# First layer's score maxima: from a selecting matmul to two rows of the query stack

## The edit

In the first layer only, `neg_max_t` becomes a tile of 8 partitions (heads) by two halves by two parts. TensorE turns the unsplit maxima; VectorE, in place of ScalarE, takes them from PSUM and splits them. SyncE then copies each part, eight heads by 256 queries, to one row of the query stack (rows 65 and 66), from SBUF to SBUF: two copies for each half of a batch. The key stack already holds ones in these rows, so the product of the stacks over 67 rows in place of 65 adds the maxima, and the selecting matmul is left out. The second layer keeps the selecting matmul.

```diff
@@ -26,7 +26,7 @@
 ROW_PAD = 64
 ROW_MAX = ROW_PAD + 1
 STACK = ROW_MAX + 2
-THROUGH_MEMORY = False
+ROWS_OF_MAXIMA = (0,)
 KV_LOADS = (1 + HM + 1) * 16
 
 E0, K0, H0 = 8, 2, 512
@@ -497,6 +497,7 @@
 
     nc = p.nc
     masked = l == 0
+    in_rows = l in ROWS_OF_MAXIMA
     HH = H // 2
     assert HH == HM
     start = p.top
@@ -504,7 +505,7 @@
     QS = [p.sb(f"q_stack{l}{u}", [STACK, H, S], fp32r) for u in (0, 1)]
     V = [p.sb(f"v{l}{u}", [P, TB, H, HV], fp32) for u in (0, 1)]
     NMAX = [p.sb(f"neg_max{l}{u}", [P, TB, H], fp32) for u in (0, 1)]
-    if THROUGH_MEMORY:
+    if in_rows:
         MT = p.sb(f"neg_max_t{l}", [HH, 2, 2, S], fp32r)
     else:
         NM2 = p.sb(f"neg_max_parts{l}", [P, 2, TB, 2, HH], fp32)
@@ -524,7 +525,6 @@
     ps_o = psum.enter_context(nc.psum_tensor(f"ps_o{l}", [P, TB, 512], fp32))
     ps_m = psum.enter_context(nc.psum_tensor(f"ps_m{l}", [P, 512], fp32))
     ps_y = ps_o[:, 0].rearrange("p (t d) -> p t d", t=TB)
-    md = p.scratch(f"md{l}", [B, 2, 2, HH, S], fp32)
     X = c["x"]
 
     first_set, stacks_set = p.sem(f"first_stacks_set{l}"), p.sem(f"stacks_set{l}")
@@ -534,7 +534,6 @@
     max_turned = p.sem(f"max_turned{l}")
     max_split = p.sem(f"max_split{l}")
     max_copied, maxima_set = p.sem(f"max_copied{l}"), p.sem(f"maxima_set{l}")
-    max_stored = p.sem(f"max_stored{l}")
     max_loaded = [p.sem(f"max_loaded{l}{part}") for part in (0, 1)]
     shifted = p.sem(f"scores_shifted{l}")
     probs_done = p.sem(f"probs_done{l}")
@@ -636,11 +635,9 @@
             def maxima(b, u, part):
 
                 sp.wait_ge(max_split, b * 4 + part * 2 + 2)
-                sp.dma_start(md[bass.ds(b, 1), part].rearrange("o a h t -> h (o a) t"), MT[:, part].bitcast(fp32))\
-                    .then_inc(max_stored, 16)
-                sp.wait_ge(max_stored, b * 32 + part * 16 + 16)
-                sp.dma_start(QS[u][ROW_MAX:STACK, part * HH:(part + 1) * HH].rearrange("a h t -> a (h t)").bitcast(fp32),
-                             md[bass.ds(b, 1), part].rearrange("o a h t -> (o a) (h t)")).then_inc(max_loaded[part], 16)
+                for low in (0, 1):
+                    sp.dma_start(QS[u][ROW_MAX + low:ROW_MAX + low + 1, part * HH:(part + 1) * HH].bitcast(fp32),
+                                 MT[:, part, low].bitcast(fp32)).then_inc(max_loaded[part], 16)
 
             sp.dma_start(R.gate[:], p.dram[f"m{l}_gate_w"]).then_inc(R.gate_loaded, 16)
             sp.wait_ge(first_set, 4)
@@ -649,14 +646,14 @@
             load_v(0, 0)
             sp.wait_ge(stacks_set, 4)
             load(1, 1, 0)
-            if THROUGH_MEMORY:
+            if in_rows:
                 maxima(0, 0, 0)
                 maxima(0, 0, 1)
 
             def batch(b, u):
                 if exists(b, 1):
                     load(b + 1, 1 - u, 1)
-                if THROUGH_MEMORY and exists(b, -1):
+                if in_rows and exists(b, -1):
                     maxima(b, u, 1)
                 if exists(b, 1):
                     load_v(b + 1, 1 - u)
@@ -664,7 +661,7 @@
                     fill(sp, b)
                 if exists(b, 2):
                     load(b + 2, u, 0)
-                if THROUGH_MEMORY and exists(b, 1):
+                if in_rows and exists(b, 1):
                     maxima(b + 1, 1 - u, 0)
             each_batch(sp, batch)
             if fill:
@@ -710,17 +707,18 @@
                 if masked:
                     nc.tensor.matmul(bank[:].rearrange("p t k -> p (t k)"), c["identb"][:],
                                      c["mask_kq"][:].rearrange("p t k -> p (t k)"), start=True, stop=False)
-                nc.tensor.matmul(bank[:], SEL[:, h % HH], MT[:, h // HH].unsqueeze(1).broadcast_to([P, TB, S]),
-                                 start=not masked, stop=False)
-                rows = ROW_PAD + 1
+                if not in_rows:
+                    nc.tensor.matmul(bank[:], SEL[:, h % HH], MT[:, h // HH].unsqueeze(1).broadcast_to([P, TB, S]),
+                                     start=not masked, stop=False)
+                rows = STACK if in_rows else ROW_PAD + 1
                 for kt in range(TB):
                     last = nc.tensor.matmul(bank[:, kt], KS[u][0:rows, h, kt * P:(kt + 1) * P], QS[u][0:rows, h],
-                                            start=False, stop=kt == TB - 1)
+                                            start=in_rows and not masked, stop=not masked and in_rows or kt == TB - 1)
                 last.then_inc(shifted, 1)
 
             def maxima_taken(b, part):
 
-                if THROUGH_MEMORY:
+                if in_rows:
                     pe.wait_ge(max_split, b * 4 + part * 2 + 2)
                 else:
                     pe.wait_ge(max_copied, b * 2 + part + 1)
@@ -776,14 +774,14 @@
             maxima_taken(0, 0)
             turn_maxima(0, 0, 1)
             pe.wait_ge(stacks_set, 4)
-            if not THROUGH_MEMORY:
+            if not in_rows:
                 pe.wait_ge(maxima_set, 2)
 
             def batch(b, u):
                 for h in range(H):
                     if h % HH == 0:
-                        if THROUGH_MEMORY:
-                            pe.wait_ge(max_loaded[h // HH], b * 16 + 16)
+                        if in_rows:
+                            pe.wait_ge(max_loaded[h // HH], b * 32 + 32)
                         else:
                             pe.wait_ge(max_copied, b * 2 + h // HH + 1)
                     shift(b, u, h)
@@ -855,7 +853,7 @@
                 dve.wait_ge(max_turned, b * 2 + part + 1)
                 if exists(b, -1):
 
-                    dve.wait_ge(max_stored, b * 32 + part * 16 - 16)
+                    dve.wait_ge(max_loaded[part], b * 32)
                 rows = ps_m[0:HH, 0:S]
                 nc.vector.tensor_copy(MT[:, part, 0], rows).then_inc(max_split, 1)
                 dve.wait_ge(max_split, b * 4 + part * 2 + 1)
@@ -915,11 +913,11 @@
                 for h in range(H):
                     parts = list(R_CHOOSE.get(h, ())) if exists(b, -2) else []
                     if exists(b, 1):
-                        if THROUGH_MEMORY and h in TURN_MAXIMA:
+                        if in_rows and h in TURN_MAXIMA:
                             split_turned(b + 1, TURN_MAXIMA[h])
                         for n in units(h):
                             reduce(b + 1, 1 - u, n)
-                            if n % HH == HH - 1:
+                            if not in_rows and n % HH == HH - 1:
                                 split_maxima(b + 1, 1 - u, n // HH)
                             if parts:
                                 R.choose(dve, b - 2, parts.pop(0))
@@ -1006,9 +1004,9 @@
                             R.exp(act, b - 2, ps_m)
                     if h == COPY_O and exists(b, -1):
                         copy_o(b - 1)
-                    if exists(b, 1) and h in TURN_MAXIMA:
+                    if not in_rows and exists(b, 1) and h in TURN_MAXIMA:
                         copy_maxima(b + 1, TURN_MAXIMA[h])
-            if not THROUGH_MEMORY:
+            if not in_rows:
                 act.wait_ge(maxima_set, 2)
                 copy_maxima(0, 0)
                 copy_maxima(0, 1)
```

## The program it belongs to

```python
scores = jnp.einsum('bhqd,bhkd->bhqk', q, k) / jnp.sqrt(jnp.float32(D_K))
scores = jnp.where(mask == 0, jnp.float32(-1000000000.0), scores)
probs = jax.nn.softmax(scores, axis=-1)
attn = jnp.einsum('bhqk,bhkd->bhqd', probs, v)
...
x = x + _L0_xattn_ref(_layernorm(x, axis=-1), ctx_1024, ctx_1024, mask_1x1xSxS2_ik0, ...)
x = x + _L0_ffn_ref(_layernorm(x, axis=-1), ...)
x = x + _L1_xattn_ref(_layernorm(x, axis=-1), ctx_1024, ctx_1024, ...)
x = x + _L1_ffn_ref(_layernorm(x, axis=-1), ...)
```

## Where the time went without the edit

| | |
|---|---|
| median of three runs | 1303.76 us (1300.43 to 1306.07) |
| profiled execution, own time | 1306.49 us |
| its span in the trace | 1304.8 us |
| TensorE matmul busy | 982.8 us, 75% |
| VectorE busy | 712.5 us, 55% |
| ScalarE busy | 455.2 us, 35% |
| DMA, mean over the span | 139 GB/s |
| selecting matmul, both layers | 256 matmuls, 135.7 us busy |

### One profiled run, no edit

One profiled execution on the slowest core, in us unless ns is written; L12 is line 12 of the kernel. 1 busy time (PEld: TensorE's weight loads), 2 busy tenths in 40 slices (PEclk: granted clock), 3 DMA queues, 4 the chain that ended last, 5 costly groups with the idle time before them and its releaser, 6 DMA issues. The chain is left out here.

```text
span 1304.8 us, 22622 instructions
## 1 busy us (share of the span) xinstructions
PE 982.8 (75%) x6193; PEld 790.9 (61%) x6194; DVE 712.5 (55%) x2070; ACT 455.2 (35%) x928; POOL 450.4 (35%) x421
## 2 busy tenths in 40 slices
PE   3918999999455999990252999888509999999561
PEld 2816778786343666670241777666308999998561
DVE  3536555654421666655773567787523555554464
ACT  1402444445000444440020444445205555554310
POOL 1062010001170111116718003344445555553776
PEclk9968999999697999996585789999758999999785
DMA  6869677770297122213135656462127766662343
GB/s 204 296 148 185 146 162 173 194 200 33 70 366 266 53 65 64 62 44 90 58 127 81 95 87 122 97 120 74 46 97 240 220 210 204 211 222 80 91 125 117
DMA packets 132462, 180.84 MB, mean 139 GB/s; under 512 B 14960, under 2 KB 112696, under 8 KB 129328
## 3 DMA queue, kind: packets, MB, share of 16 engines
q1 hardware_dynamic: 104464, 137.08, 40.3%
q0 software_dynamic: 9216, 24.93, 6.0%
q10 hardware_dynamic: 18720, 18.10, 4.2%
HBM read 109.00 MB, written 71.30 MB: 138 GB/s over the span
## 5 line engine op out<-in xcount | busy, mean ns | idle before, releaser
L852 DVE TENSOR_REDUCE neg_max<-ps_s 128x2 f32<-128x512 f32 x256 | 171.8, 688 | 144.4 <-PE ps_s L689 142.7
L996 ACT ACTIVATE probs<-ps_p 128x512 f32<-128x512 f32 x256 | 151.8, 597 | 155.3 <-PE ps_p L717 151.0
L689 PE MATMUL ps_s<-k_stack,q_stack 65*128 65x256 f32 x512 | 135.2, 363 | 35.3 <-DMA q_stack<-qd 29.4
L713 PE MATMUL ps_p<-neg_max_t,one_head 128*128 128x512 f32 x256 | 135.7, 530 | 0.2 <-ACT probs L996 0.2
L689 PEld LDWEIGHTS ps_s<-k_stack,q_stack 65*128 65x128 f32 x512 | 98.3, 216 | 45.3 <-issue 28.7
L1197 POOL TENSOR_TENSOR m_rstd<-m_var,minus_half 128x2 f32<-128x2 f32 x16 | 11.4, 713 | 310.0 <-DVE m_var L1191 310.0
L2007 POOL TENSOR_TENSOR m_w_low<-m_w,m_w_high 128x1024 fp32r<-128x1024 f32 x32 | 77.1, 2410 | 107.4 <-ACT m_w_high L2052 107.3
L717 PEld LDWEIGHTS ps_p<-q_stack,k_stack 65*128 65x128 f32 x512 | 100.7, 197 | 15.2
L717 PE MATMUL ps_p<-q_stack,k_stack 65*128 65x256 f32 x512 | 104.5, 286 | 0.0
L1639 ACT ACTIVATE ht<-ps_m0ht,m_ln 128x128 f32<-128x128 f32 x160 | 60.2, 457 | 71.7 <-PE ps_m0ht L1610 71.7
L1692 POOL TENSOR_TENSOR h_rstd<-h_var,minus_half 128x1 f32<-128x1 f32 x40 | 21.7, 542 | 167.6 <-DVE h_var L1671 167.6
(11 more groups left out here) (248 smaller groups left out, 2474.5 us busy)
## 6 DMA issues: line engine op xcount, KB each, us to landing
m_w<-in_m_w SPq DMA_DIRECT2D x96, 256.0 KB, 3.4
k_stack<-kd SPq DMA_DIRECT2D x96, 128.0 KB, 3.7
q_stack<-qd SPq DMA_DIRECT2D x96, 128.0 KB, 5.6
slots_in<-zero_row SPq DMA_DIRECT2D x8, 1280.0 KB, 9.0
kd<-k_parts SPq DMA_DIRECT2D x32, 256.0 KB, 3.2
vd<-v_ones SPq DMA_DIRECT2D x16, 512.0 KB, 4.6
qd<-q_parts SPq DMA_DIRECT2D x32, 256.0 KB, 2.5
v<-vd SPq DMA_DIRECT2D x16, 512.0 KB, 5.3
```

Of the source, the lines that this page charges most:

```text
L689: last = nc.tensor.matmul(bank[:, qt], QS[u][0:ROW_PAD + 1, n, qt * P:(qt + 1) * P], KS[u][0:ROW_PAD + 1, n], start=not masked, stop=not m ...
L713: nc.tensor.matmul(bank[:], SEL[:, h % HH], MT[:, h // HH].unsqueeze(1).broadcast_to([P, TB, S]), start=not masked, stop=False)
L852: nc.vector.tensor_reduce(NMAX[u][:, :, n], ps_s[n % 2][:], AX.X, ALU.max, negate=True).then_inc(reduced, 1)
L996: nc.scalar.activation(PT[:, h % NP], ps_p[h % 2][:], ACT.Exp).then_inc(probs_done, 1)
```

## A guess before measuring

TensorE was the limit, with the DMA queue then holding batches to about 22.5 us: 5.3 us saved in six batches, 9.3 in the last two, 50 together, less about 8 at the start, net 42; predicted 1262 us, range 1236 to 1293.

## Timing with the edit

The edit saved 0.55% of the run time.

| | before | after |
|---|---|---|
| median of nine runs each | 1306.41 us (1300.43 to 1309.54) | 1297.39 us (1294.13 to 1307.27) |
| ratio | | 0.9945, 95% interval 0.9923 to 0.9966 |
| profiled execution, span | 1306.49 us, 1304.8 us | 1303.47 us, 1301.7 us |
| TensorE matmul busy | 982.8 us | 974.9 us |

The kernel became faster by 0.55%, some 7 us by the ratio (the two medians stand 9 us apart), where 42 us were forecast; the time lies above the range. The profiled execution took 1303.47 us, 6 us over the median.

A forecast was written before the change was run, and what follows sets the result against it.

The forecast's parts named there:

- The price: First layer's attention: each selecting matmul takes TensorE 580 ns, so removing 128 of them saves 74 us in all.
- A batch of 18.5 us, if TensorE stayed the limit: Middle of the first layer's attention: 27.8 us a batch less 9.3 us for sixteen selecting matmuls leaves 18.5 us.
- VectorE gets two short splits and is not near its limit: Each first-layer batch: ScalarE loses two small copies, VectorE gets two short splits instead; neither engine is near its limit.
- The DMA queue will not follow: First layer's batches: queue busy 20.6 us a batch, maxima queued behind loads; TensorE waits, making a batch about 22.5 us.
- The start gives back about 8 us: Start of first layer's attention: two exposed copies before the first head and the second batch's late load cost about 8 us.

## Review

### Why the prediction was wrong

The forecast was 1262 us (1236 to 1293); the kernel took 1297.39 us. The direction was right, the size was not. The main cause of the small gain is that the removed matmul was cheap: it held TensorE for 0.23 us, not the 0.58 us that its row shows. More than half of that was lost again (1.48 us a batch kept of 3.71): 1.1 us of each batch to the place of VectorE's new split, which came back when the split was moved, and 1.1 us that is lost even when the matmul is left out with nothing in its place.

- The price: 580 ns for each selecting matmul, 74 us for all 128. This is the step that failed. 580 ns is the length of one record from its start to its modelled end, and the next matmul starts inside it. Issued twice, each selecting matmul added 0.232 us (18.56 us for 80 heads; 32.5 us for the kernel, 1304.41 to 1336.90 us), so 128 of them are worth 30 us. The trace of before could have told: the TensorE groups from 140 to 300 us add up to 278 us of busy time in 160 us. So could its start times: `shift`, with the selecting matmul, takes 0.69 us there, and `score`, the same mask and products without it, 0.47 us. The Trainium skill ("TensorE: Matmul & The Clock Gate", sections "Single matmul latency" and "Back-to-back issue gap") keeps the two apart: by its formulas, an estimate, a bf16 matmul of 512 columns at full clock has a latency of (398 + 512)/2.4 = 379 ns but, by itself, a gap of about 216 ns to the next. The trace agrees with this gap (0.23 us), and its records of 512 columns are 385 to 391 ns for bf16 but 580 ns for the f32 selection; the 131 ns that the second section measured in a stream with weight loads was not seen here.
- A batch of 18.5 us, if TensorE stayed the limit. With 3.7 us off, 24.2 us of 27.9 remain. With the selecting matmul simply left out the batch took 25.35 us, since TensorE, which had no idle time in the middle of the stage before, now has 2.2 us of it in 125 us. Start times show more than this idle time: at three places in a batch (the routing counts, the turn of the attention output, the turn of the second half's maxima) TensorE now goes on 0.13 to 0.15 us behind the VectorE instruction that it depends on, where it had 0.36 to 0.55 us to spare before, and each of these steps is 0.2 to 0.3 us longer than its matmuls ask for. Averaged over five batches that is about 0.75 of the missing 1.1 us a batch; the rest stays open.
- VectorE gets two short splits and is not near its limit. It is not, but the split came in a bad place. The turned maxima stay in the only bank for small products until VectorE, after its routing work of head 14, has read them twice (0.41 us each), and TensorE needs this bank at head 0: 0.75 us a batch on average, 1.7 us in the last batch but one. With the split put back ahead of the turn and the copy back on ScalarE, rows kept, five batches fell from 132.2 to 126.8 us (1.1 us a batch) and the kernel from a ratio of 0.9945 to 0.9868, 1288.07 us.
- The DMA queue will not follow and stretches the batch from 18.5 to 22.5 us. Not so: no wait for a transfer stands among those of TensorE in the middle of the stage, and a batch with the row copies (25.36 us, with the split back ahead of the turn) is as long as one with none (25.35 us). Since TensorE shortened the batch by 1.5 us and not by 9, the queue was never tried at the pace I had reckoned with; whether it would bind at 20 us was not tested.
- The start gives back about 8 us, by two exposed copies and a late load of the second batch. The first exponential comes at 115.0 and 113.7 us in two traces of the changed kernel, at 114.7 and 116.7 us before, so no delay by the copies shows. The late load stopped TensorE for 3.6 us in the trace with the split back ahead of the turn, where the clock was full, and for 0.3 and 0.7 us in the two traces of the changed kernel, where it was at its lower level until about 128 and 129 us. In the kernel before it was at that level until about 109 us in one trace and 119 us in the other. How much of this difference is chance and how much the program's, two traces each do not tell.

The sum, with the stage cut at GpSimd's once-a-batch instruction: 7.4 us gained in five middle batches, the same in both pairs of traces. First and last batches moved between +3.9 and -4.0 us (start +1.6 and -2.5, rest +2.3 and -1.5), where the clock's two levels lie differently in each trace. The measured ratio is worth 7.2 us (1306.41 x 0.0055).

### What to carry to other kernels

Price a matmul by the whole step around it, from the step's start to the next step's start, with it and without it, or by issuing it twice. Neither the length of its record (0.58 us here) nor the distance to the next start (0.42 us) was its price (0.23 us). Where the groups of an engine add up to more than the window, the records overlap. When an engine that never waited gets shorter, expect part of the gain back as waits for neighbours, and look first at who holds a shared buffer last. A small copy that moves to another engine is priced by its place in that engine's order, not by its length.

### What the runs showed of the hardware

- The records of consecutive matmuls overlap so far that the two 256-column products of `shift` take 0.23 us from start to next start behind the selecting matmul and 0.43 us behind the mask, and their mean record goes from 280 to 375 ns with no change in their columns.
- SBUF-to-SBUF copies of eight partitions into one row of 8 KB, four a batch, left the batch as it was (25.36 beside 25.35 us), with DMA busy 0.76 of the time beside 0.81.
- The granted clock reached full at about 109 us in one execution of a program and at about 119 us in another; and behind the same stop of TensorE it fell to 0.50 in one execution and stayed at 1.00 in the next.
